# Second route's logits made inside the scan, and gated rows inside the attention's loop

### What is the reference?

```python
x = L0_attn_x                                          # [8, 512, 128]
x = x + 0.5 * _L0_ffn_ref(_layernorm(x), gate_w, ...)  # mixture of experts 0: 8 experts, top 2
x = x + _L0_attn_ref(_layernorm(x), ...)               # rmsnorm, conv, gated scan by chunks of 32
x = x + 0.5 * _L0_ffn_ref(_layernorm(x), gate_w, ...)  # mixture of experts 1, same weights
x = x + 0.5 * _L1_ffn_ref(_layernorm(x), ...)          # gated layer ("gated0")
x = x + _L1_attn_ref(_layernorm(x), ...)               # causal attention, 16 heads of 8
x = x + 0.5 * _L1_ffn_ref(_layernorm(x), ...)          # gated layer again

# mixture of experts: logits = x @ gate_w; the two highest of 8 choose the experts and their weights
# scan layer:  out = residual + ((mixed scan) * gate) @ out_proj_w
# gated layer: r = sigmoid(xr @ W_r.T); k = relu(xk @ W_k.T)**2; out = r * (k @ W_v.T)
#              xr and xk mix each token with the one before it
```

### Which lines change?

Scan. A new helper `scan_norm` handles two sets of statistics in one call: those that row c needs on entering the scan, and the final layernorm of the row that left it three turns earlier. After row b, ScalarE copies `op` to X, VectorE takes the final statistics, GpSimd finishes them together with row b+3's (the last three: two by GpSimd, one by VectorE), ScalarE normalises into XF, which is stored for the experts, and TensorE transposes XF and makes the logits, which ScalarE copies to L. The residual is added on TensorE, by a product of X with the identity into `op`, in place of VectorE's add. Route 1 then begins with the reduction of L.

Last block. Gated rows go one by one; rows 0 to 2 (EARLY) ahead of the loop, rows 3 to 7 inside it, at fixed units of groups 2 and 3, with all their products in `misc`. The sum of their experts' outputs, statistics and gathers also go into the loop. The sigmoid is made as a tanh, so that one ScalarE table serves the block.

```diff
 # scan, VectorE
+def finished_stats(d):
+    dve.wait_ge(x_done, d + 1)
+    dve.wait_ge(ln.ready, d + LAG - 1)
+    ln.stats(dve, d + LAG, lambda u: X[:, d * TPB + u, :], DONE)
...
+if b is not None and b > 0:
+    finished_stats(b - 1)
...
-dve.wait_ge(projected, b + 1)
-dve.wait_ge(x_plus, b * TPB + TPB)
-nc.vector.tensor_tensor(xb, op[:], xb, ALU.add).then_inc(x_done, 1)
 # scan, ScalarE (d = b - 2)
+    if u == 2 and d is not None and d > 0:
+        logits_copy(d - 1)
...
+if b is not None and b > 0:
+    x_copy(b - 1)
+if d is not None:
+    normalise_final(d, range(2))
...
+    normalise_final(d, range(2, TPB))
...
+    final_copy(d)
 # scan, GpSimd: one tile's gathers stand inside finish, where it waits for ScalarE's guess
-if more and c > 0:
-    gather(pool, c + 1, range(2))
+ln.finish(pool, nc.gpsimd, c, (lambda: gather(pool, c + 1, range(1))) if 0 < c < B - 1 else None)
 # scan, TensorE
+turn_final(d)
...
 nc.tensor.matmul(mp[:], MIX[:], FIN[:], start=True, stop=True).then_inc(mixed, 1)
+nc.tensor.matmul(op[:], IDENT, X[:, b * TPB:(b + 1) * TPB, :].rearrange("p t d -> p (t d)"), start=True, stop=False)
+if d is not None:
+    logits(d)
 pe.wait_ge(fg_ready, b + 1)
 for u in range(TPB):
-    last = nc.tensor.matmul(op[...], FG[...], OUTP[:], start=True, stop=True)
+    last = nc.tensor.matmul(op[...], FG[...], OUTP[:], start=False, stop=(u == TPB - 1))
 # scan, after the last row, ScalarE
+logits_copy(B - 3); normalise_final(B - 2, range(TPB)); x_copy(B - 1); final_copy(B - 2)
+ln.guess(act, B - 1 + LAG)
+logits_copy(B - 2); normalise_final(B - 1, range(TPB)); final_copy(B - 1); logits_copy(B - 1)
 # route: statistics, normalising, stores, transposes and logits only for k == 0
-for b in range(B):
+for b in range(B) if k == 0 else ():
 # last block, TensorE, ahead of the loop
-gated_pair(0)
-gated_pair(1)
-pe.wait_ge(gated0, 4)
+gated_row(0)
+gated_row(1)
+pe.wait_ge(gated0, 2)
 turn_x(0)
...
 for u in range(NT):
+    if u == 6:
+        turn0(2); pe.wait_ge(z_ready, 1); turn_x(1)
     unit_score(0, u)
-gated_pair(2)
+key_project0(2)
+gate_project0(2)
 for u in range(NT):
+    if u == 6:
+        pe.wait_ge(z_ready, 2); value_project0(2)
     unit_score(1, u)
-gated_pair(3)
-pe.wait_ge(gated0, B)
+pe.wait_ge(gated0, EARLY)
 # last block, TensorE, in the loop
+if g == 2 and EARLY <= b + 3 < B and u == 1:
+    pe.wait_ge(cn_ready, s - 1); turn0(b + 3)
+if g == 2 and EARLY <= b + 3 < B and u == 4:
+    key_project0(b + 3)
+if g == 2 and EARLY <= b + 3 < B and u == 6:
+    gate_project0(b + 3)
+if g == 3 and EARLY <= b + 3 < B and u == 6:
+    pe.wait_ge(z_ready, b + 3); value_project0(b + 3)
 if s > 0 and u == 8:
+    if g == 2:
+        pe.wait_ge(r0_ready, min(b + 4, B))
...
     elif g == 3:
         pe.wait_ge(z_ready, min(b + 3, B))
+        pe.wait_ge(gated0, min(b + 4, B))
     turn_ctx(s - 1)
```

More of the change, by code:

```diff
@@ L18 @@
 LN_EXP = "natural_log_exp_and_others"
+EXP_TANH = "exp_and_others"
 P = 128
@@ L225, in layernorm, with scan_norm, spans, stats @@
                         minus=lambda h, u, r=0: MR[:, h, r, u:u + 1], roots=ROOT, ready=ln_ready, stats=stats, guess=guess, finish=finish)
+        def scan_norm(name, c):
+            NEW, DONE = slice(0, TPB), slice(TPB, 2 * TPB)
+            ST = sb(name + "_ST", [P, 2, 2 * TPB, 6], F32, c)
+            MEAN, VAR, A0, A1, SUM, LESS = (sb(f"{name}_m{k}", [P, 2, 2 * TPB], F32, c) for k in range(6))
+            VE, ROOT, SQ, HALF, MR = (sb(f"{name}_v{k}", [P, 2, 3 * TPB], F32, c) for k in range(5))
+            stats_done, link_sem, ready = (sem(name + s) for s in ("_stats_done", "_link", "_ready"))
+            ve_ready, ln_done, guessed = (sem(f"{name}_{s}") for s in ("ve_ready", "ln_done", "guessed"))
+            LINKS = 5 + 4
+            counted = lambda turn: TPB * (min(turn + 1, B) + max(0, turn - 2))
+            def spans(turn):
+                lo, hi = (0 if turn < B else TPB), (2 * TPB if turn >= 3 else TPB)
+                return slice(lo, hi), slice(TPB + lo, TPB + hi), slice(0 if turn < B else 2 * TPB, TPB + hi)
+            def stats(dve, turn, x_tile, at=NEW):
+                for u in range(TPB):
+                    nc.vector.bn_stats(ST[:, turn % 2, at.start + u, :], x_tile(u)).then_inc(stats_done, 1)
+            def guess(act, turn):
+                h, (_, _, wide) = turn % 2, spans(turn)
+                act.wait_ge(ve_ready, turn + 1)
+                nc.scalar.activation(SQ[:, h, wide], VE[:, h, wide], ACT.Ln).then_inc(ln_done, 1)
+                act.wait_ge(ln_done, turn + 1)
+                nc.scalar.activation(ROOT[:, h, wide], SQ[:, h, wide], ACT.Exp, scale=-0.5).then_inc(guessed, 1)
+            def finish(eng, run, turn, meanwhile=None):
+                h, (rows, first, wide) = turn % 2, spans(turn)
+                eng.wait_ge(stats_done, counted(turn))
+                ch = Chain(eng, link_sem, turn * LINKS)
+                st = [ST[:, h, rows, k] for k in range(6)]
+                total, mean, less, var, a0, a1 = (v[:, h, rows] for v in (SUM, MEAN, LESS, VAR, A0, A1))
+                ve, half, root, sq = (v[:, h, wide] for v in (VE, HALF, ROOT, SQ))
+                run.tensor_tensor(a0, st[2], st[5], ALU.add)
+                run.tensor_tensor(total, st[1], st[4], ALU.add)
+                ch.link(run.tensor_tensor(a1, st[1], st[4], ALU.subtract))
+                run.tensor_scalar(less, total, -0.5, None, ALU.mult)
+                run.tensor_scalar(a0, a0, 1.0 / D, None, ALU.mult)
+                ch.link(run.tensor_scalar(a1, a1, 0.5, None, ALU.mult))
+                ch.link(run.tensor_tensor(a1, a1, a1, ALU.mult))
+                ch.link(run.tensor_tensor(var, a1, a0, ALU.add))
+                if turn < B:
+                    run.tensor_scalar(VE[:, h, NEW], VAR[:, h, NEW], 1.0 + EPS_RMS, EPS_RMS * EPS_LN, ALU.mult, ALU.add)
+                ch.link(run.tensor_scalar(VE[:, h, first], var, EPS_LN, None, ALU.add))
+                eng.sem_inc(ve_ready, 1)
+                run.tensor_scalar(half, ve, -0.5, None, ALU.mult)
+                if meanwhile is not None:
+                    meanwhile()
+                eng.wait_ge(guessed, turn + 1)
+                ch.link(run.tensor_tensor(sq, root, root, ALU.mult))
+                ch.link(run.tensor_tensor(sq, sq, half, ALU.mult))
+                ch.link(run.tensor_scalar(sq, sq, 1.5, None, ALU.add))
+                ch.link(run.tensor_tensor(root, sq, root, ALU.mult))
+                if turn < B:
+                    run.tensor_tensor(MR[:, h, NEW], LESS[:, h, NEW], ROOT[:, h, NEW], ALU.mult)
+                run.tensor_tensor(MR[:, h, first], less, ROOT[:, h, first], ALU.mult).then_inc(ready, 1)
+                assert ch.n == LINKS
+            RMS, LN, FINAL = 0, TPB, 2 * TPB
+            return Norm(mean=None, rstd=lambda turn, kind, u: ROOT[:, turn % 2, kind + u:kind + u + 1],
+                        minus=lambda turn, kind, u: MR[:, turn % 2, kind + u:kind + u + 1],
+                        roots=ROOT, ready=ready, stats=stats, guess=guess, finish=finish), RMS, LN, FINAL, DONE
@@ L247, in route @@
                 HALF = TILES // 2
-                ln = layernorm(n + "ln", c, tiles=HALF, halves=2)
-                XN = sb(n + "XN", [P, TILES, D], F32, c)
-                XT = sb(n + "XT", [P, 2, S], F32, c)
+                if k == 0:
+                    ln = layernorm(n + "ln", c, tiles=HALF, halves=2)
+                    XN = sb(n + "XN", [P, TILES, D], F32, c)
+                    XT = sb(n + "XT", [P, 2, S], F32, c)
+                    TP = [ps(f"{n}TP{h}", [P, S], F32, c) for h in range(2)]
+                    LG = ps(n + "LG", [P, TILES, E], F32, c)
                 t8 = lambda s: sb(n + s, [P, TILES, E], F32, c)
-                L, L2, Q, ONE1, ONE2, POS = (t8(s) for s in ("L", "L2", "Q", "ONE1", "ONE2", "POS"))
+                L2, Q, ONE1, ONE2, POS = (t8(s) for s in ("L2", "Q", "ONE1", "ONE2", "POS"))
                 QM = sb(n + "QM", [P, TILES], F32, c)
@@ L296, in _ @@
                             sp.dma_start(WS[:, :, 1, :], w3.rearrange("e p f -> p e f")).then_inc(loaded["w13"], 16)
-                        for b in range(B):
[L299 to L302, removed]
+                            for b in range(B):
+                                sp.wait_ge(xn_ready, (b + 1) * TPB)
+                                sp.dma_start(XS.rearrange("(t p) d -> p t d", p=P)[:, b * TPB:(b + 1) * TPB, :],
+                                             XN[:, b * TPB:(b + 1) * TPB, :]).then_inc(xn_stored, 16)
                             sp.dma_start(W2[:], w2.rearrange("e (c p) d -> p e c d", p=P)).then_inc(loaded["w2"], 16)
@@ L434, in turn @@
                             last.then_inc(turned, 1)
-                        turn(0)
-                        for b in range(B):
+                        if k == 0:
+                            turn(0)
+                        for b in range(B) if k == 0 else ():
                             if b + 1 < B:
@@ L724, in scan_layer @@
```

(117 more changed lines are left out.)

263 lines of the change are left out of this document (153 added, 110 removed).

### What does the profiler show before the change?

The page is one execution under the profiler, slowest core; times in us unless marked ns, Lnnn a source line. Parts: engine busy times, 40 slices in busy tenths (PEclk is TensorE's granted clock), DMA queues, the critical chain, the costliest instruction groups (busy, mean ns, idle before and its releaser), DMA issues. The chain is left out here.

```text
span 1267.7 us, 20169 instructions
## 1 busy us (share of the span) xinstructions
PE 993.8 (78%) x6596; PEld 746.4 (59%) x6596; DVE 848.8 (67%) x1782; ACT 560.8 (44%) x1090; POOL 415.3 (33%) x815
## 2 busy tenths in 40 slices
PE   3479999945666644699999616679999999999986
PEld 3369999942223234599999615355555555555445
DVE  7667777734888776777777446637676676676636
ACT  1023333324556421233333244236666665665575
POOL 0064444227876100544443177211033033031011
PEclk9999999986988955699999958599999999999998
DMA  8312222211110011122222221414434434434202
GB/s 275 100 46 56 55 56 55 47 55 33 31 29 26 0 34 34 36 53 55 55 55 51 84 68 51 131 30 119 118 93 139 121 93 129 118 84 140 66 12 67
DMA packets 86518, 91.97 MB, mean 73 GB/s; under 512 B 20624, under 2 KB 57616, under 8 KB 86352
## 3 DMA queue, kind: packets, MB, share of 16 engines
q1 hardware_dynamic: 77328, 72.05, 19.4%
q0 software_dynamic: 9088, 18.63, 6.3%
HBM read 61.01 MB, written 30.67 MB: 72 GB/s over the span
## 5 line engine op out<-in xcount | busy, mean ns | idle before, releaser
L504 POOL DMA_INDIRECT m_XB<-xs_scratch,m_TOKEN x156 | 167.1, 1071 | 342.4 <-POOLq L286 164.0
L1364 ACT ACTIVATE a_PT<-a_scoret 128x512 f32<-128x512 f32 x320 | 185.0, 603 | 143.0 <-PE a_scoret L1519 113.2
L1160 DVE TENSOR_REDUCE a_RAW<-a_score 128x4 f32<-128x1024 f32 x128 | 154.9, 1215 | 102.4 <-PE a_score L1509 68.3
L1506 PE MATMUL a_score<-a_KPAD,a_Q 128*128 128x512 f32 x320 | 150.3, 477 | 19.3 <-DMA a_KPAD<-qk_scratch 16.4
L532 DVE TENSOR_TENSOR m_H<-m_up,m_G 128x512 f32<-128x512 f32 x156 | 107.1, 687 | 83.6 <-issue 72.6
L577 ACT ACTIVATE m_G<-m_gp 128x512 f32<-128x512 f32 x156 | 93.6, 600 | 150.2 <-PE m_gp L616 150.2
L669 POOL DMA_INDIRECT c_GB<-ys_scratch,SLOT x128 | 126.4, 987 | 101.6 <-issue 37.1
L633 PE MATMUL m_yp<-W,m_H 128*128 x1248 | 152.2, 275 | 1.9 <-DVE m_H L532 1.9
L1519 PE MATMUL a_scoret<-a_QPAD,a_K 128*128 128x512 f32 x320 | 150.0, 470 | 4.7 <-ACT a_PT L1364 2.8
L633 PEld LDWEIGHTS m_yp<-W,m_H 128*128 128x128 f32 x1248 | 146.2, 192 | 2.2 <-issue 2.2
L190 POOL TENSOR_TENSOR a_ln_m<-a_ln_ST 128x4 f32<-128x4 f32 (+1 forms) x15 | 3.4, 229 | 337.2 <-DVE a_ln_ST L170 337.2
(11 more groups left out here) (323 smaller groups left out, 2098.8 us busy)
## 6 DMA issues: line engine op xcount, KB each, us to landing
ys_scratch<-m_Y SPq DMA_DIRECT2D x78, 128.0 KB, 1.8
qk_scratch<-a_HI SPq DMA_DIRECT2D x32, 256.0 KB, 3.3
a_Q<-qk_scratch SPq DMA_DIRECT2D x32, 256.0 KB
a_K<-qk_scratch SPq DMA_DIRECT2D x32, 256.0 KB
a_KPAD<-qk_scratch SPq DMA_DIRECT2D x128, 48.0 KB
a_QPAD<-qk_scratch SPq DMA_DIRECT2D x128, 48.0 KB
WS<-in_w_dram SPq DMA_DIRECT2D x2, 2048.0 KB, 12.8
xs_scratch<-m_XN SPq DMA_DIRECT2D x16, 256.0 KB, 2.4
```

What stands on the lines that cost most here:

```text
L504: nc.gpsimd.indirect_dma_start(XB[:, i % IN, t, :], None, XS, bass.IndirectOffsetOnAxis(ap=TOKEN[:, at:at + 1], axis=0)).then_inc(rows_in[ ...
L1160: nc.vector.tensor_reduce(out.rearrange("p o j -> p (o j)"), read, axis=AX.XY, op=ALU.max).then_inc(max_done, 1)
L1364: nc.scalar.activation(PT[:, s % 2, u, :], scoret[u % 2][:], ACT.Exp, scale=SCALE).then_inc(exp_done, 1)
L1506: last = nc.tensor.matmul(bank, Q[:, s % 2, qt * P:(qt + 1) * P], KPAD[:, s % 2, :, kb * P:(kb + 1) * P], start=True, stop=(qt != kb))
```

### How long did it take before?

| | us |
|---|---|
| median of 3 runs | 1266.63 |
| profiled execution | 1269.5 |
| span of its profile | 1267.7 |
| PE, DVE, ACT, POOL busy | 993.8, 848.8, 560.8, 415.3 |
| scan's last add to X ends | 455.3 |
| route 1's first reduction of the logits begins | 489.9 |
| last expert output is stored | 719.3 |
| attention's loop begins | 853.0 |
| last exponentials of the loop end | about 1218 |

### What did the forecast say?

Three stages, each with its own limit: route 1's serial chain, the scan's well filled engines, the last block's start and full TensorE loop. Terms -19 - 4 - 21 (-51 with 30 back) - 1 = -45 us give 1221 us, range 1203 to 1240.

### What happened to the run time?

New time over old: 0.9703, so faster.

With the change the kernel takes 1227.18 us (median of 4 runs, 1225.28 to 1229.46), against 1264.57 us before (median of 4 runs, 1260.44 to 1269.58). The ratio is 0.9703, with a 95% interval of 0.9661 to 0.9746: faster by 37 us. The profiled execution after took 1226.34 us, with a span of 1224.4. The profiled execution before took 1269.5, about 5 us above its median, so the two traces differ by 43 us.

The account below looks back on a forecast made before the run.

Parts of the forecast that it names:

- The route's chain: Route 1, scan's last add to first reduction: the 34.6 us chain goes, 16 us remain for the last row, about -19.
- The scan: Inside the scan: VectorE loses 1.25 and 0.69 us per row, gains 0.9; other engines gain work; 4 us less overall.
- The last block up to the loop: Last block, with two rows ahead: first projection near 767 us, loop near 802 instead of 853.0, so 51 us less.
- The loop: Last block's attention loop: five moved rows cost 5 us each in products and about 1 in waits; 30 us come back.
- The tail: Behind the last block's loop: one ScalarE table load before the tail goes, about 1 us less.
- The strongest way to the other side: Loop and scan: each moved row stalls 10 us, scan takes 3 us more per row; about 1285 us; slower 0.03.

### Why was the prediction right, and where it was wrong?

The kernel became faster by 37 us, from 1264.6 to 1227.2; 1221 was forecast.

**The main cause.** The attention's loop begins 53 us sooner after the last expert's store (133.7 us before, 80.3 after), because three rows of the first gated layer stand ahead of it and no longer eight; the loop gives 20 to 30 us of it back. With the last block alone changed, the kernel took 1241.3 us, 23 less than before. The second cause is route 1, whose chain became 22 us shorter. Against both stands a loss of 14.5 us in the scan. With scan and route alone changed, the kernel took 1257.3 us, only 7 less.

**The route's chain, -19 forecast, -22 measured.** The forecast took the chain of 34.6 us and left 16 for the last row's tail. Measured from row 7's product with the gate to the first reduction, it fell from 38.1 to 15.9 us. From the start of the last row's copy to the reduction 11.5 us pass, where 16 were left. The mechanism was right.

**The scan, -4 forecast, +14.5 measured. This is the step that failed.** The forecast counted VectorE's gain and loss per row, noted that the other engines "gain work too", and wrote "I expect little: 4 us less over all rows". The added work did cost little on balance: with the whole change, but with GpSimd's gathers in their old order, row 7 reached its product with the gate at 450.8 us (451.8 before), and the kernel took 1214.6 us. It wasn't free: the five full rows took 97.6 us with it and 93.7 without, and the shorter last two rows took that back. What made the loss was a line of the diff that the forecast named nowhere: in GpSimd's queue, the gathers of two tiles ahead of the finishing (the small instructions that turn a row's statistics into its scales) became those of one tile inside it. Six of a row's eight gathers then stand behind the finishing in place of four, and gathers, landing, sum, statistics and finishing become a closed ring, 21.3 us long in a row of the changed kernel, where a row of the kernel before took 18.06. The kernel before with this order alone took 1277.8 us, 13.4 more, and reached row 7's product 11.3 us later. In the traces it shows as GpSimd waiting 3.8 us for statistics in each of five full rows of the changed kernel, and 1.2 us at most in three of the kernel before.

**The last block up to the loop, -51 forecast, -53 measured.** The loop was put at 802 us and began at 790.8; 8.8 of those 11 us come from earlier stages. The cause that the forecast named, that four pairs stand ahead of the loop, was right: with three rows there TensorE was busy 33.2 us less and waited 18.0 us less for normalised rows. Counted from the last store, the attention's first projection was put at 47.7 us and came at 44.

**The loop, +30 forecast, +20 to +30 measured.** That a loop with TensorE busy 47.6 of 50 us can't hide added products was right. In the first pair of traces busy time rose by 20.2 us and length by 20.4; in the means of three profiles each, by 24 and 27. The loop of the first trace of the kernel before was 5 us longer than the two others of the same loop, so the 20 is the low end; whether the term was a little too large or right can't be told from this spread. The moved products' own waits, for VectorE's `a_ZL` and ScalarE's `a_KR`, came to 6.6 us over five rows, near the 1 us a row that was forecast. With three quarters of those products left out the time fell by only 7.5 us, and TensorE's waits for the padded keys' load rose from 4.5 to 10.3 us, so part of the added time stood where the loop would have waited anyway. How much stays open.

**The tail, -1 forecast, -1.5 measured.** One ScalarE table load of 1.28 us, at 1223.1 us in the kernel before, is gone.

**The strongest way to the other side** was a stall of 10 us for each moved row, with 3 us more per scan row, to 1285 us. Its terms give a little more: 9 us above the 1 us of waits for five rows and 3 us for eight make +24 on top of -45 + 45, which from 1266.6 us gives about 1291. The scan's half nearly came true: full rows went from 18-19.5 us to 20.5-22.5, though for the most part by the gathers' order and not by a fuller scan (2.35 us a row, of which the added work alone made 0.8). The loop's half didn't: a moved row cost 4 to 6 us in all.

So the terms that were forecast as -19 - 4 - 21 - 1 = -45 came out in the two traces as -22 + 14.5 - 33 - 1.5, with -1 in the second route and its experts, which the forecast put at nothing: -43. About 5 of it is the long loop in the trace of the kernel before; against a loop of 364.3 us, the mean of its two other traces, the sum is -38, near the measured -37. The scan took 18.5 us more than forecast; the route (3), the stage ahead of the loop (2), the loop (4), the tail (0.5) and the second route's rest (1) gave 11 or 12 back. That the forecast total stood only 6 us from the measured time is to that extent luck.

### What carries over to other kernels?

An in-order queue's place for an asynchronous transfer is a cost of its own: work that stands behind the consumer's last step joins the ring of transfer, consumer and next transfer, and work ahead of it covers the landing. Before costing what a diff adds to each engine, read what it reorders in an engine's queue that has no slack, here GpSimd's, which in the kernel before waited for other engines less than 1 us in a row of 18 (VectorE had more busy time). And moving work out of a stage that is half idle into one that is full paid here, where the stage that it left was a chain: 53 us left, 20 to 30 came back. A sum that comes out near the measured time doesn't show that its terms are right; here the stages and the runs with one part changed did the checking.

### What did the runs show of the hardware?

- The place of gathers in GpSimd's queue cost 2.4 us a row with nothing else changed (18.06 to 20.44 us): with six of eight behind the finishing in place of four, GpSimd waited 2.9 to 3.0 us for statistics in every row. The Trainium skill's "GPSIMD Engine Reference", section 8 (Key points), says that GpSimd is the only engine for indirect and gather DMAs; all 128 gathers of expert outputs in a trace here are on GpSimd, no run tried another engine, and what was varied is their place in its queue.
- Products took longer behind a long gap. In the kernel before, the scan's projections `s_pdt` and `s_pv` (two products each) took 1.12 and 1.02 us after 1.79 us without a product; in the changed kernel, after 4.54 us without one, 2.07 and 1.92. From 330 to 450 us the granted clock was 0.86 in the kernel before and 0.83 in the changed one. In the words of the Trainium skill's "TensorE: Matmul & The Clock Gate", Part 1, "the default state is throttled, and activity releases the throttle"; these rows agree. The length of one gap doesn't settle it: in the change with the gathers in the old order, `s_pdt` took 2.08 us after a gap of 2.79 in one row and 1.12 after 2.78 in the next.
- The same loop took 364.1, 364.5 and 369.5 us in three profiles, and the new one 389.9, 394.3 and 394.4. A term of 5 us can't be read from one pair of traces.
